# Order of transfers and buffer places in an eight-core layer: recurrence, norms and a fake-quantized LoRA FFN

**Profile.** The page is one execution under the profiler, slowest core; times in us unless marked ns, Lnnn a source line. Parts: engine busy times, 40 slices in busy tenths (PEclk is TensorE's granted clock), DMA queues, the critical chain, the costliest instruction groups (busy, mean ns, idle before and its releaser), DMA issues.

```text
span 707.0 us, 8671 instructions; the slowest of 8 cores (694.4 to 707.0 us)
## 1 busy us (share of the span) xinstructions
PE 631.0 (89%) x2857; PEld 281.2 (40%) x2914; DVE 343.3 (49%) x387; ACT 284.1 (40%) x353; POOL 162.8 (23%) x186
## 2 busy tenths in 40 slices
PE   1899897998867993998999999997999999999996
PEld 0334343443323441333444444442444444444442
DVE  0759995986875973897783002332330322000232
ACT  1346652477856831981146620013662002442000
POOL 4400004264010000400763701323320222200130
PEclk9989998999888996999999999998999999999999
DMA  8999999665479995157454101122230122000111
GB/s 130 187 262 279 224 255 331 247 204 197 165 219 304 333 302 208 62 179 238 150 178 170 69 1 61 59 86 93 100 110 1 59 89 90 1 1 1 60 60 59
DMA packets 20353, 102.97 MB, mean 146 GB/s; under 512 B 2643, under 2 KB 2771, under 8 KB 17366
## 3 DMA queue, kind: packets, MB, share of 16 engines
q1 hardware_dynamic: 18582, 91.94, 38.3%
q0 software_dynamic: 1728, 10.49, 9.1%
HBM read 91.93 MB, written 20.97 MB: 160 GB/s over the span
## 4 chain that ended last, share of the span: by engine, by line
PE 59%; DMA 17%; DVE 11%; issue 7%; ACT 3%; POOL 2%; DVEq 0%; SPq 0%; POOLq 0%; ACTq 0%
PE pO L749 27%; PE pF L733 24%; DMA lnr<-xtok 6%; DMA rawp<-wpjP 5%; DMA xr<-xTt 4%; PE pF L642 4%; DVE samax L1058 2%; DVE wpj L1112 2%; ACT rre L918 1%; DVE samax L1051 1%; DVE lnr L1152 1%; DVE wfc L1103 1%; PE pF L666 1%; PE pO L700 1%; DMA rre<-wpjP 1%
## 5 line engine op out<-in xcount | busy, mean ns | idle before, releaser
L733 PE MATMUL pF<-ybuf,wfc 128*128 128x512 bf16 x1002 | 236.1, 392 | 5.7 <-ACT G L930 4.5
L749 PE MATMUL pO<-wpj,G 128*128 128x512 bf16 x1005 | 225.9, 379 | 3.8 <-DVE wpj L1112 1.6
L930 ACT ACTIVATE G<-pF,sv,sscal 128x512 bf16<-128x512 f32 x128 | 99.0, 775 | 219.6 <-PE pF L733 216.0
L733 PEld LDWEIGHTS pF<-ybuf,wfc 128*128 128x128 bf16 x1024 | 102.4, 100 | 132.1 <-issue 19.6
L749 PEld LDWEIGHTS pO<-wpj,G 128*128 128x128 bf16 x1024 | 99.7, 98 | 124.2 <-issue 4.2
L1169 DVE SCALAR_TENSOR_TENSOR lnr<-pO,sscal,lnr 128x1024 f32<-128x1024 f32 x15 | 19.2, 1283 | 200.3 <-PE pO L749 191.1
L642 PE MATMUL pF<-xr,win 128*128 128x512 bf16 x314 | 74.9, 399 | 23.3 <-DMA win<-winE 15.8
L642 PEld LDWEIGHTS pF<-xr,win 128*128 128x128 bf16 x320 | 32.1, 101 | 65.6 <-issue 32.2
L517 POOL TENSOR_TENSOR lnr<-lnr,bbc 128x1024 f32<-128x1024 f32 x14 | 32.8, 2347 | 67.7 <-DMA lnr<-xtok 67.7
L1034 DVE TENSOR_TENSOR_SCAN srb<-decay,carry,ub 128x512 f32<-128x512 f32 x32 | 41.0, 1281 | 10.8 <-ACT ub L865 7.6
L1058 DVE TENSOR_REDUCE samax<-rawp 128x1 f32<-128x2048 f32 x16 | 36.3, 2280 | 19.4 <-DMA rawp<-wpjP 19.4
(11 more groups left out here) (97 smaller groups left out, 458.7 us busy)
## 6 DMA issues: line engine op xcount, KB each, us to landing
rawp<-wpjP SPq DMA_DIRECT2D x9, 2048.0 KB, 12.4
rawq<-wfcQ SPq DMA_DIRECT2D x8, 2048.0 KB, 31.2
rre<-wpjP SPq DMA_DIRECT2D x16, 512.0 KB, 6.6
lnr<-aspill SPq DMA_DIRECT2D x16, 512.0 KB, 3.2
yout<-lnr SPq DMA_DIRECT2D x15, 512.0 KB, 2.7
lnr<-xtok SPq DMA_DIRECT2D x14, 512.0 KB, 4.4
aspill<-lnr SPq DMA_DIRECT2D x14, 512.0 KB, 4.7
xr<-xTt POOLq DMA_DIRECT2D x5, 1024.0 KB, 28.0
```

Source lines behind the costliest of these rows:

```text
L733: mm = t.matmul(fb(n), qdst(q)[:, k, 128 * m:128 * m + 128], ybuf[tt][:, k, :], start=(k == 0), stop=(k == NCH - 1))
L749: return t.matmul(pO[b % 2][:, 512 * h:512 * h + 512], G[:, gslot(m), 128 * (b % 4):128 * (b % 4) + 128], pdst(m)[:, 512 * h:512 * h + 512 ...
L930: s.activation(G[:, p, :], fb(n), AF.Gelu, bias=col(C_BFC, m), scale=sscal[:, 1:2]).then_inc(f_free, 1)
```

**Starting point.**

| what | value |
|---|---|
| time before, median of 3 | 710.15 us (708.86 to 711.91) |
| profiled execution | 708.54 us; its span on the slowest core (core 6) 707.0 us |
| spans of the eight cores | 694.4 to 707.0 us |
| TensorE busy | 631.0 us, 89% of the span |
| VectorE, ScalarE, GpSimd busy | 343.3, 284.1 and 162.8 us |
| mean granted TensorE clock, core 6 | 0.959 |
| TensorE busy at 113 to 130 us, 190 to 222 us, 255 to 284 us | 13.17 of 17, 22.43 of 32, 15.96 of 29 us |
| TensorE busy at 284 to 303, 303 to 330, 470 to 490 us | 17.74 of 19, 24.08 of 27, 15.36 of 20 us |

**Computes.**

```python
# x: (2, 8192, 1024); W_in, W_out: 1024 x 1024; W_fc: 4096 x 1024; W_proj: 1024 x 4096; LoRA rank 16
h   = x @ W_in.T + b_in
s_t = s_{t-1} * decay + B_p * h_t ; y_t = C_p * s_t          # per channel, along the tokens
a   = layernorm(y @ W_out.T + b_out) * gamma + beta
x   = layernorm(x + a)

def fake_quant_weight(w):                                    # per tensor, 8 bits
    scale = max(abs(w)) / 127
    return clip(round(w / scale), -128, 127) * scale
def linear(x, W, b, A, B):
    return x @ fake_quant_weight(W).T + b + 2 * (x @ A.T) @ B.T

x   = layernorm(x + linear(gelu(linear(x, W_fc, ...)), W_proj, ...))
```

**Patch.**

- SyncE issues x of blocks 0 and 1 ahead of beta and gamma, and `rawq[4]` behind them.
- GpSimd does `rstd1(0)` ahead of a wait for the last scan and a memset.
- Octs of W_proj get another order and a third rotating place, `rawp4`, over `ybuf[2]` and `ybuf[3]`; places and order of the rows read again change with it, and five of these rows instead of nine are issued ahead of the last oct.
- TensorE does group 2 of the last position of tile 0 ahead of the transpose for W_proj's maximum.
- `fold_pj` waits for its own earlier folds only up to fold 12 and at fold 24.
- GpSimd does `zb(9)` behind `rstd1(12)` and `rstd2(12)`.
- W_in comes in five transfers instead of four, the first of them, half as large as before, ahead of the halo tile.

```diff
-PLACES = [10, 11, 8, 9, 6, 7, 0, 1, 3, 2, 5, 4, 10, 11, 8, 9, 6, 7, 10, 11]
+PLACES = [6, 7, 0, 1, 3, 10, 11, 8, 9, 2, 5, 4, 6, 7, 10, 11, 8, 9, 5, 4]
-PORD = [(7, 1), (6, 1), (5, 1), (4, 0), (3, 1), (2, 0), (1, 1), (0, 0)]
+PORD = [(7, 1), (6, 4), (5, 1), (4, 4), (0, 0), (3, 1), (2, 4), (1, 1)]
...
+        rawp.append(gat("rawp4", [128, 4, D], F32, ybuf[2]))
...
+                    elif s == 4:
+                        q.wait_ge(e_full, 2 * len(EORD))
+                        q.wait_ge(d_sp[4], 16)
+                        q.wait_ge(d_sp[5], 16)
+                        q.wait_ge(l_zb, 6)
...
+                    elif place >= 8:
+                        q.wait_ge(s_amax, 30)
...
-                load_q(4)
-                q.dma_start(out=gbc[:], in_=gam.broadcast_to([128, D])).then_inc(d_gb, 16)
-                q.dma_start(out=bbc[:], in_=bet.broadcast_to([128, D])).then_inc(d_gb, 16)
                 q.wait_ge(c_bsp, 1)
                 load_x(0)
                 load_x(1)
+                q.dma_start(out=bbc[:], in_=bet.broadcast_to([128, D])).then_inc(d_gb, 16)
+                q.dma_start(out=gbc[:], in_=gam.broadcast_to([128, D])).then_inc(d_gb, 16)
+                load_q(4)
...
                 load_p(0)
-                load_again(12)
-                load_again(13)
                 load_p(1)
-                q.wait_ge(d_sp[4], 16)
-                q.wait_ge(l_zb, 6)
-                q.wait_ge(d_sp[5], 16)
-                load_again(14)
-                load_again(15)
                 spill(6)
                 load_p(2)
                 spill(7)
                 load_p(3)
+                load_p(4)
                 q.wait_ge(l_add, NHALF)
+                load_again(12)
+                load_again(13)
+                load_p(5)
+                load_p(6)
+                load_again(14)
+                q.wait_ge(l_xb, NHALF)
+                load_again(15)
+                q.wait_ge(t_full, NHALF)
                 load_again(16)
-                load_again(17)
-                load_p(4)
-                load_again(18)
-                load_again(19)
-                load_p(5)
-                q.wait_ge(t_full, NHALF)
-                load_again(20)
-                load_p(6)
+                load_p(7)
                 ...
                 load_a(1)
-                load_p(7)
+                for i in range(17, 21):
+                    load_again(i)
...
-                q.wait_ge(h_free, 30)
+                q.wait_ge(h_free, 26)
                 load_x(8)
                 load_x(9)
-                q.wait_ge(h_free, 24)
+                q.wait_ge(h_free, 32)
                 load_o(8)
...
+                def load_win(i):
+                    e = slice(i, i + 1) if i < 2 else slice(2 * i - 2, 2 * i)
...
+                load_win(0)
                 load_tile(-1)
-                for i in range(4):
+                for i in range(1, 5):
+                    load_win(i)
...
                 add_beta(1)
+                rstd1(0)
                 g.wait_ge(s_scan, WG)
                 g.memset(la[:], 0.0).then_inc(c_la, 1)
-                rstd1(0)
...
-                for b in range(4, 8):
+                for b in range(4, 7):
                     rstd3(b)
                     zb(b + 2)
+                rstd3(7)
                 rstd1(12)
                 rstd2(12)
+                zb(9)
...
                 fc_group(0, 7, 1)
+                fc_group(0, 7, 2)
                 maxima(1)
-                fc_group(0, 7, 2)
                 fc_group(0, 7, 3)
...
-                    if i:
+                    if 0 < i <= 12:
                         v.wait_ge(h_free, i)
+                    elif i == 24:
+                        v.wait_ge(h_free, 22)
```

More of the change, by code:

```diff
@@ L128, in build_nc @@
         rawp = [gat(f"rawp{s}", [128, 4, D], F32, wpj[s]) for s in range(4)]
+        assert addr(ybuf[3]) == addr(ybuf[2]) + 8192
+        rawp.append(gat("rawp4", [128, 4, D], F32, ybuf[2]))
         rre = [gat(f"rre{i}", [128, D], F32, wpj[3], 4096 * i) for i in range(4)]
@@ L170, in build_nc @@
         d_x = [sm("d_x0"), sm("d_x1"), sm("d_x2")]
-        d_win = [sm(f"d_win{i}") for i in range(4)]
+        d_win = [sm(f"d_win{i}") for i in range(5)]
         d_wout = sm("d_wout")
@@ L339, in store @@
                     q.dma_start(out=yout[128 * b:128 * b + 128, :], in_=lnr[b % 2][:]).then_inc(d_out[b % 2], 16)
-                q.wait_ge(d_win[3], 16)
+                q.wait_ge(d_win[4], 16)
                 load_q(0)
@@ L480, in load_tile @@
                     g.dma_start(out=x[:].rearrange("p c n -> p (c n)"), in_=xTt[n + 1]).then_inc(d_x[XSLOT[n + 1]], 16)
+                def load_win(i):
+                    e = slice(i, i + 1) if i < 2 else slice(2 * i - 2, 2 * i)
+                    g.dma_start(out=win[:, e, :, :].rearrange("p e c n -> p e (c n)"),
+                                in_=winE[:, e, :]).then_inc(d_win[i], 16)
+                load_win(0)
                 load_tile(-1)
-                for i in range(4):
-                    g.dma_start(out=win[:, 2 * i:2 * i + 2, :, :].rearrange("p e c n -> p e (c n)"),
-                                in_=winE[:, 2 * i:2 * i + 2, :]).then_inc(d_win[i], 16)
+                for i in range(1, 5):
+                    load_win(i)
                 g.memset(nhalf[:], -0.5)
@@ L636, in w_in @@
                         k0 = 8 * (n + 1) + e
-                        if n < 0 and e % 2 == 0:
-                            t.wait_ge(d_win[e // 2], 16)
+                        if n < 0 and (e < 2 or e % 2 == 0):
+                            t.wait_ge(d_win[e if e < 2 else e // 2 + 1], 16)
                         if k0 >= 3:
@@ L885, in z_place @@
                     if b in (NHALF, NHALF + 1):
-                        s.wait_ge(h_free, 23)
+                        s.wait_ge(h_free, 31)
                     elif b >= 2:
```

**After the run.** The kernel now needs 3.4% less time.

The changed kernel took 685.82 us (median of 4, 684.83 to 686.27) against 709.72 us, a ratio of 0.966 with a 95% interval of 0.963 to 0.968. That is 24 us less. A few executions of these kernels ran with one die at a lower granted clock and took up to some 80 us longer; the ratios and intervals here leave them out, the medians do not. Its profiled execution took 684.83 us, with a span of 683.3 us on core 4, the slowest.

The account below looks back on a forecast made before the run. TensorE, busy 631 of 707 us, was taken as the bound, so only its idle stretches could be won: 6 + 8 + 8 + 1 + 4 = 27 us, less some 4 for collisions, so 23: 687 us, range 678 to 699.

Parts of the forecast that it names:

- The fold loop: Folding W_fc while reducing W_proj: VectorE's early waits of 3.37 and 6.00 us for octs both go, giving perhaps 8 us.
- The last oct and the group behind it: End of the fold loop: 6 us from fewer rereads ahead of the last transfer, 2 from a matmul group moved forward.
- Norm 12: rstd stood behind a reload; VectorE waited 8.11 us for it and TensorE 4.54 us: 4 us to win.
- Norm 0: Start of the kernel: most of VectorE's 7.54 us wait for rstd goes, and W_fc's folds start sooner: 6 us.
- The folds of W_proj: Folds behind the last oct, close to TensorE's own rate: fewer self-waits and earlier rereads give 1 to 2 us.
- the reserve: Some 4 us taken back from the summed gains for transfers that now collide and the other cores' own waits.
- The first transfers of W_in: The first W_in transfer moves no bytes off the path to tile 0: no gain.
- The three steps that worked: The fold loop, the last oct with the matmul group, and norm 12, forecast at 8, 8 and 4 us.
- The pile-up of rereads: Slower case: rereads behind the last oct queue up, folds wait in the 44 us fold stage, gains lost: 714 us.

**Why the prediction was right in its sum, and where its steps were not.**

**The main cause is the third place for the octs of W_proj, with the order of transfers that uses it.** With these alone (the octs' places and order, and the order of the rereads) the kernel took 696.7 us against 712.5 us, 15 of the 24 us. VectorE paces the stretch in which it folds W_fc and reduces W_proj, and before it stood there for octs (19.4 us in four waits) that could be asked for only when the oct before them in the same place was reduced: the second was issued at 193.6 us, 0.1 us after that reduction, with the DMA engines idle for the 7 us before. The last wait is what is left, 5.3 us. With the places as before and only 2.5 MB of rereads taken from in front of the last octs, the kernel stayed at 1.001 of its time. So the gain came from when the octs are asked for, and not from fewer bytes ahead of them; the third place apart from the new order was not run.

**The fold loop.** The prediction gave the two early waits 8 us, holding back for TensorE's own work. From the first to the last fold the median core took 79.1 us instead of 88.8: 9.7 us. The mechanism was right. The two waits were 9.4 us on the slowest core before, and TensorE's own work took nothing of that back.

**The last oct and the group behind it.** The prediction gave 6 and 2 us. The step from the last fold to the maximum fell by 4.0 us (18.0 to 14.0), and the one from there to the first fold of W_proj by 2.1 (8.4 to 6.3). The latter stays at 8.2 to 9.0 us in every run that kept the old order of the matmul group, which gives it to that order. The prediction laid the former to fewer rereads ahead; with those alone it was 1.3 us. The rest came with the third place, by which the seventh oct is asked for at about 228 us instead of 245 and is no longer in the last one's way: that one took 10.7 us from issue to its reduction instead of 15.6; this reading is from the two timelines, no run isolates it.

**Norm 12.** The prediction took 4 us, the wait alone. The last stretch fell by 7.3 us, from 378.4 to 371.1, and with the reordering of GpSimd alone it fell the same (371.2). The term was mis-sized: the granted clock after the wait of 4.54 us was 0.50 for 3 us and not 1.00 again until 497 us, and 24 matmuls took 8.08 us instead of 5.2. This clock cost of 2.9 us was missed. Over the eight cores it was 1.5 to 3.1 us, and with the wait it gives each core's gain within 0.2 us. The Trainium skill, page "TensorE: Matmul & The Clock Gate", section "What's actually happening", says that the gate passes half of the pulses after TensorE has been idle and all of them when it is busy again for a while; the trace agrees, with 0.50 and 1.00.

**Norm 0: the step that failed.** The prediction said that VectorE's chain from norm 0 sets the start of the folds, and took 6 us. The addition did come sooner, by 6 us on the slowest cores and 3.7 us by the medians, and the first fold came no sooner (165.3 against 163.7 us, and 166.0 to 167.8 us in other runs with the start as before). With x's order and the rstd alone the kernel took 1.001 of its time. VectorE was one of two limits of nearly the same length. The other was a spill of 512 KB that ScalarE needs landed before it evacuates block 10: it took 21 us in the queue, and it let ScalarE go at 127.4 us before and 127.6 us after on the slowest cores. The gain of norm 0 became a longer wait there, 10.5 instead of 4.1 us, and a new idle stretch of TensorE, 7.0 us, with 3 us lost to the low clock behind it. Leaving out 1 MB of loads of gamma and beta speaks for the queue's load as what sets it: ScalarE got past the spill 3 to 4 us sooner, the first fold came 5 us sooner, and the kernel took 681.6 us instead of 685.8. That run also takes away a wait of GpSimd for gamma and beta; but norm 0's addition, which hangs on that wait, came 1.6 us later in it, so the norm's chain is not what moved the folds. How the 5 us divide is not shown. Exchanging the last piece of W_fc with the spill did not help (0.970 of the kernel before, the changed kernel 0.966).

**The folds of W_proj and the reserve.** The prediction gave the folds 1 to 2 us; they took 43.4 us instead of 43.6, so fewer self-waits bought nothing measurable. The first transfers of W_in were given nothing, and the last scan ended no sooner (a median of 109.1 us against 108.4). The three steps that worked were given 8 + 8 + 4 us, and 9.7 + 6.1 + 7.3 us came by the medians. So they gave 3 us more than foreseen, norm 0 gave nothing of its 6, and the 4 us kept back for collisions covered the rest: that the sum came within 2 us, 687 against 685.8, was in part luck. The pile-up of rereads that could have made it slower did not come; the fold stage kept its length with four rows more behind the last oct.

**What to carry to other kernels.**

Where a stream of loads goes through places that a slow reader frees, look at when each load was issued, not only at how long it took: here a place more moved the issue, and 2.5 MB fewer in front of the last loads bought nothing. Before a wait is counted as gain, look in the same microseconds for a second wait on another engine; here ScalarE's wait of 4.1 us for a store was in the trace before, and it took all of the gain. An idle stretch of TensorE is priced with the clock behind it, read from the windows just after.

**What the runs showed that I had not expected.**

- The median core gained 21 us, the time of the slowest 24. The cores also drew together, from 694.4 to 707.0 us before to 676.6 to 683.3 us after, in part because the fold loop of 85.7 to 91.0 us became one of 79.0 to 81.2 us on every core.
- A spill that nobody reads for 200 us was on the path for the slot that it empties, and took 21 us for 512 KB.
- Removing 4.5 us of idle time at a place where TensorE is otherwise saturated gave 7.2 to 7.3 us by the medians, alone and with the rest of the change.
